# Copying the low halves of two planes in one DMA, with the high steps taken further ahead

## The edit

The low halves of planes 0 and 1, and of planes 2 and 3, are copied together: two DMAs for each pair in place of four, each twice as large, issued when the second plane of the pair has its low half. The low steps of either plane wait for the pair. TensorE's order changes: in strip A plane 2's high steps come ahead of plane 0's low steps, and in strip B both planes of a pair have their high steps before the low steps of either.

```diff
+        LOW_GROUPS = (((0, 1), (2, 3)), ((0, 1), (2, 3)))
...
+        def low_group(s, g):
+
+            return next(group for group in LOW_GROUPS[s] if g in group)
...
-            def shift_low(it, s, g):
+            def shift_low(it, s, group):
                 a, e = H_CUT[s], H_CUT[s + 1]
-                sp.wait_ge(lo_ready[s], nth(it, g))
-                sp.dma_start(h_odd[64:128, g, 1, a:e, :], h_even[0:64, g, 1, a:e, :]).then_inc(lo_shifted[s][g], 16)
-                sp.dma_start(h_odd[0:64, g, 1, a + 1:e + 1, :], h_even[64:128, g, 1, a:e, :])\
-                    .then_inc(lo_shifted[s][g], 16)
+                planes, signal = slice(group[0], group[-1] + 1), lo_shifted[s][group[0]]
+                sp.wait_ge(lo_ready[s], nth(it, group[-1]))
+                sp.dma_start(h_odd[64:128, planes, 1, a:e, :], h_even[0:64, planes, 1, a:e, :]).then_inc(signal, 16)
+                sp.dma_start(h_odd[0:64, planes, 1, a + 1:e + 1, :], h_even[64:128, planes, 1, a:e, :])\
+                    .then_inc(signal, 16)
...
                     for s in range(STRIPS):
-                        for g in range(GROUPS):
-                            shift_low(it, s, g)
+                        for group in LOW_GROUPS[s]:
+                            shift_low(it, s, group)
...
             def transposed_low(it, s, g):
                 if it > 0:
-                    pe.wait_ge(lo_shifted[s][g], it * SHIFT_DMA)
+                    pe.wait_ge(lo_shifted[s][low_group(s, g)[0]], it * SHIFT_DMA)
...
                     transposed_high(it, A, 0)
                     transposed_high(it, A, 1)
+                    transposed_high(it, A, 2)
                     transposed_low(it, A, 0)
-                    transposed_high(it, A, 2)
                     transposed_low(it, A, 1)
                     transposed_high(it, A, 3)
                     transposed_low(it, A, 2)
                     transposed_low(it, A, 3)
-                    for g in range(GROUPS):
+                    for g in (0, 2):
                         transposed_high(it, B, g)
+                        transposed_high(it, B, g + 1)
                         transposed_low(it, B, g)
+                        transposed_low(it, B, g + 1)
```

## The computation

```python
def nnmf_conv2d(x, weight, n_iterations=25, padding=1, groups=4):
    w = jnp.abs(weight)
    w = w / (w.sum(axis=(1, 2, 3), keepdims=True) + EPS)
    x = x / (x.sum(axis=1, keepdims=True) + EPS)
    N, C, H, W = x.shape                       # 8, 96, 56, 56
    h0 = jnp.full((N, O, H, W), 1.0 / O, dtype=x.dtype)
    def body(i, h):
        recon = conv_transpose2d(h, w, padding, groups)
        ratio = x / (recon + EPS)
        h = h * conv2d(ratio, w, padding, groups)
        return h / (h.sum(axis=1, keepdims=True) + EPS)
    return lax.fori_loop(0, n_iterations, body, h0)
...
x_norm = layernorm_cf(x, ln1_w, ln1_b)
x = x + nnmf_conv2d(jax.nn.relu(x_norm), w_nnmf)
xl = jnp.transpose(x, (0, 2, 3, 1))
h = layernorm_last(xl, ln2_w, ln2_b)
h = jax.nn.gelu(h @ w1 + b1, approximate=False) @ w2 + b2
return jnp.transpose(xl + h, (0, 3, 1, 2))
```

## The kernel as it stood

| what | value |
|---|---|
| time, median of 3 runs | 918.18 us |
| profiled execution, its own time | 919.54 us |
| span of the slowest core (core 0) | 917.8 us |
| spans of all cores | 910.3 to 917.8 us |
| TensorE busy | 863.0 us, 94% |
| VectorE busy | 685.6 us, 75% |
| ScalarE busy | 568.0 us, 62% |
| GpSimd busy | 487.3 us, 53% |
| copies of low halves | 384, 52.5 KB each |

### One profiled run, no edit

How to read it: one execution, slowest core, us unless ns; L and a number is a source line. 1 busy time by engine, 2 the same in 40 slices (tenths; PEclk the granted TensorE clock), 3 DMA queues, 4 the chain that set the end, 5 groups by cost and what they waited for, 6 DMA issues and landing times.

```text
span 917.8 us, 17106 instructions; the slowest of 8 cores (910.3 to 917.8 us)
## 1 busy us (share of the span) xinstructions
PE 863.0 (94%) x6536; PEld 419.1 (46%) x6536; DVE 685.6 (75%) x1328; ACT 568.0 (62%) x1064; POOL 487.3 (53%) x512
## 2 busy tenths in 40 slices
PE   7789999999999999999999999999999999999678
PEld 4435444444544544454454445444445444444234
DVE  6868777877977887797787778778778777876631
ACT  3737566756856765675675667568567656755252
POOL 2246556655755665575565566557556656754000
PEclk9999999999999999999999999999999999999799
DMA  4033112212211311221131122123113112212142
GB/s 115 9 96 73 44 39 63 56 37 53 67 40 39 73 47 41 58 64 38 44 73 44 38 63 55 37 54 71 35 40 73 47 40 59 55 40 51 71 151 77
DMA packets 58626, 52.12 MB, mean 57 GB/s; under 512 B 16208, under 2 KB 58288, under 8 KB 58416
## 3 DMA queue, kind: packets, MB, share of 16 engines
q1 hardware_dynamic: 52320, 48.32, 21.3%
q10 hardware_dynamic: 6224, 2.71, 1.2%
HBM read 6.63 MB, written 4.42 MB: 12 GB/s over the span
## 4 chain that ended last, share of the span: by engine, by line
PE 64%; DMA 9%; POOL 8%; DVE 7%; SPq 6%; ACT 3%; issue 2%; POOLq 0%; DVEq 0%
PE ps L461 34%; PE ps L420 21%; DMA h_odd<-h_even 7%; POOL h_even L372 6%; SPq L301 4%; PE ps L406 3%; PE ps L470 2%; SPq L302 2%; POOL usum L367 2%; DVE h L907 2%; DVE h L924 2%; DVE ps L921 1%; DVE ps L920 1%; PE ps L582 1%; DMA xn<-in_x_shifted_dram 1%
## 5 line engine op out<-in xcount | busy, mean ns | idle before, releaser
L461 PE MATMUL ps<-r_even,wt_c 128*64 128x392 f32 x1200 | 405.4, 493 | 5.6 <-ACT r_odd L670 3.7
L461 PE MATMUL ps<-r_odd,wt_c 128*64 128x392 f32 x1200 | 405.5, 493 | 0.0
L420 PE MATMUL ps<-h_odd,wt_t 128*64 128x392 f16 (+1 forms) x1728 | 325.7, 345 | 20.9 <-DMA h_odd<-h_even 20.6
L420 PE MATMUL ps<-h_even,wt_t 128*64 128x392 f16 (+1 forms) x1728 | 325.7, 345 | 0.0
L356 POOL TENSOR_TENSOR xseed<-xn,seed 128x392 f32<-128x392 f32 (+1 forms) x200 | 214.9, 1091 | 110.3 <-ACT seed L660 99.6
L420 PEld LDWEIGHTS ps<-h_odd,wt_t 128*64 128x64 f16 x1728 | 183.7, 109 | 156.9 <-DMA h_odd<-h_even 40.4
L461 PEld LDWEIGHTS ps<-r_even,wt_c 128*64 128x64 f32 x1200 | 162.9, 136 | 195.1 <-issue 184.6
L372 POOL TENSOR_TENSOR h_even<-h,h_even 128x392 f16<-128x392 f32 x192 | 167.9, 890 | 62.1 <-ACT h_even L680 61.6
L907 DVE TENSOR_TENSOR h<-h,ps 128x392 f32<-128x392 f32 x192 | 105.4, 560 | 111.5 <-PE ps L461 110.8
L420 PEld LDWEIGHTS ps<-h_even,wt_t 128*64 128x64 f16 x1728 | 183.7, 109 | 0.2
L461 PEld LDWEIGHTS ps<-r_odd,wt_c 128*64 128x64 f32 x1200 | 162.8, 136 | 32.2 <-issue 32.2
(11 more groups left out here) (80 smaller groups left out, 581.7 us busy)
## 6 DMA issues: line engine op xcount, KB each, us to landing
h_odd<-h_even SPq DMA_DIRECT2D x384, 52.5 KB, 2.0
r_odd<-r_even SPq DMA_DIRECT2D x100, 101.5 KB, 2.1
r_odd<-r_even SPq DMA_DIRECT2D x100, 87.0 KB, 2.2
x_res<-in_x_phases_dram SPq DMA_DIRECT2D x1, 1568.0 KB, 7.8
y_scratch<-h SPq DMA_DIRECT2D x2, 784.0 KB, 7.5
n_scratch<-xn SPq DMA_DIRECT2D x2, 784.0 KB, 5.1
m_n<-n_scratch SPq DMA_DIRECT2D x8, 147.0 KB
m_y<-y_scratch SPq DMA_DIRECT2D x8, 147.0 KB
```

The costliest lines, as they stand in the source:

```text
L420: last = pe.matmul(dst[tile:tile + 64], wt_t[:, w_part, g, kx, :, :] .rearrange("p a b -> p (a b)"), src[:, g, h_part, a:e, col:col + W], ...
L461: last = pe.matmul(dst[tile:tile + 64], wt_c[:, g, kx, :, :].rearrange("p a b -> p (a b)"), src[:, g, a:e, kx:kx + W], start=kx == 0, stop ...
```

## On the chip

Slower: a run takes 3.4% more time than it did.

The changed kernel takes 950.25 us (median of 4 runs, 948.75 to 950.40) against 917.74 us before (4 runs on the same chip, 916.77 to 918.87): a ratio of 1.0341, 95% interval 1.0326 to 1.0356. The profiled execution took 950.37 us. The range of the prediction, 900 to 920 us, missed it, and the sign was wrong.

The account below looks back on a forecast made before the run. TensorE was taken to bound the kernel. Strip B starting 0.7 us earlier, partly given back by plane 0's later ratio copy, netted 0.4 us a pass, 9 us over 24 passes: 909 us, between 900 and 920.

Parts of the forecast that it names:

- gap ahead of the first convolution: Strip B's plane 0 result comes 0.45 us later; its ratio copy, ending near 473.45, sets the convolution's start, formerly 473.83.
- strip A ends 0.7 us earlier: Strip A's copies take four issues instead of eight, ending near 464.9; strip B starts near 465.9 instead of 466.65.
- the 2.1 taken from the ratio's copies: Landing time in us assumed for strip A's doubled copies, from ratio copies of 101.5 KB; the small ones take 2.0.
- The way to slower that was named: Strip A ends no earlier, B's plane 0 1.15 us late, convolution 0.3 us later each pass: 925 us; slower's chance 0.20.
- the amount queued by SyncE in an issue of 1.39 us: In the slower case, strip A's one long issue depends on the amount queued and falls on the doubled copies too.

## Afterwards

### Why the prediction was wrong

**The main cause: the order of strip B.** The change takes the high steps of planes 0 and 1 ahead of plane 0's low steps, so that plane's result comes six steps later. Put alone into the kernel before, with every copy as it was, this order took 941.75 us against 920.77: 21 us, where the whole change lost 32.5. ScalarE, which takes up that result, stood idle 37.9 us for TensorE's results with this order alone and 65.5 us in the kernel after, where it was 5.6 us before. ScalarE, GpSimd and VectorE work through the planes in a fixed order, and all that hangs on it is late. In the kernel after, TensorE's gap ahead of the first convolution of each pass is 0.72 us, where it was 0.20; and later, in a part of the passes, it waits for the ratio copy of strip A's plane 2; the convolutions are 0.33 us longer in the mean pass. The prediction saw the gap ahead of the first convolution: it had plane 0's ratio copy set the start there. But it let an earlier end of strip A pay for it, and it did not follow the fixed order on to strip A's plane 2.

**The step that failed: strip A ends 0.7 us earlier.** The prediction took TensorE's wait for low halves to come from the number of copies in SyncE's queue: with four issues in place of eight, strip A's last copy was to land sooner and strip B to start 0.7 us sooner. Strip B starts 0.34 us later. The median landing of the doubled copies is 2.3 us, not the 2.1 taken from the ratio's copies, and in the last ten passes the second pair takes 3.4 to 4.0 us. Above all, the wait that was to be removed had another cause. With 32 more warm-up matmuls at the start and the same eight single copies, TensorE's idle time for low halves fell from 20.6 to 4.5 us and the kernel took 908.01 us against 920.55. Those matmuls leave the loop's text as it is and move the packets in which TensorE's instructions arrive. Some two of them come in each pass, 16 KB each, and in the kernels with 14 warm-up matmuls one fell among strip A's copies and delayed their issue or their landing. Fewer issues do not move it. And with the packet out of the way the pairs bring nothing: their last copy is issued 0.28 us sooner than the last single copy and lands 0.28 us more slowly, so both land 5.67 us into the pass, with six low steps behind the pair in place of three.

**What the pairs cost.** A pair cannot start until its second plane has its low half, and plane 0's result waits for both. Strip A's pairs with their order, in the kernel before, took 936.84 us (16 us lost); the order without the pairs 920.55 us (nothing); strip B's pairs with their order no more than the order alone (940.94 against 941.75 us). The two halves' losses, 20 to 21 and 16 us, overlap: together they are 32.5, so that strip B's order stands for 16 to 21 us of it and strip A's pairs for 12 to 16. With the packet out of the way, strip A's pairs still cost 21.8 us (929.82 against 908.01): strip B starts 0.40 us later, and the gap ahead of the convolutions is 0.69 us against 0.20. There VectorE's copies of high halves into `h_odd` are 32.4 us longer in all (161.8 against 129.4), as more of them run beside GpSimd's work; that this makes the gap is read from timelines and was not tried apart. In the kernel after, the same copies are 16.5 us longer than before (146.1 against 129.6); how much of that reached the time is not shown.

**The way to slower that was named.** The prediction's case for a slower kernel had strip A end no earlier and strip B's plane 0 come 1.15 us late, for 925 us, and gave slower a chance of 0.20. That is what happened, but it was priced too low: 0.3 us a pass ahead of the convolution, where the wait grew by 0.52, and nothing for the 0.34 us that strip A lost, the 0.19 us in strip B's own steps or the 0.33 us in the convolutions. The cause it gave for an unchanged end of strip A, the amount queued by SyncE in an issue of 1.39 us, is not the one that the runs show: in that stretch of the kernel before an instruction packet is under way, and with the same copies queued and the packet moved the issue takes 0.58 us. That strip A ended no earlier, as this case had it, agrees by luck.

### What to carry to other kernels

A wait for a DMA isn't always a wait for its issue: before merging copies, look at what else is in the DMA queues in that stretch, instruction packets included, and move the program a little to see whether the wait moves with it. When an engine's order is changed so that it has work while it waits, ask whose input comes later by that; a first result that three other engines process in fixed order is worth more than the filler. A doubled copy starts with its last part and releases its first part with the last.

### What the runs showed of the hardware

- The page of the kernel before lists 51 packets in the instruction queue q8, 0.84 MB, 16 KB each; with 32 more matmuls on TensorE (128 more instructions in the profile) there were 52. In the kernel after, a view of the DMA queues by the microsecond has one in 749 to 750 us:

```profile
q8 instruction: 1, 0.02, 7.5%
```

  7.5% of 16 engines in 1 us is one engine busy for 1.2 us, and the copy issued at 747.80 landed after 3.83 us, where the median is 2.3. The Trainium skill ("Runtime: NRT & Kernel Launch", Instruction fetch mechanics) says that an engine's instruction memory is refilled in 16 KiB blocks by a DMA queue and that the cost is mostly hidden. The size agrees with this trace; the cost was not hidden here: moving the packets was worth 12.5 us, or 1.3%, to the kernel before.
- A VectorE copy of 64x392 elements in 16 bits took 0.27 us, and 0.8 to 1.0 us where it ran beside GpSimd's subtraction or multiplication of two tensors; the slow copies looked at ended 0.13 to 0.14 us after GpSimd's instruction did. The Trainium skill ("SBUF — State Buffer", Who interferes with whom) says that a copy in VectorE's two-port mode and a GpSimd instruction lock each other out for a whole instruction; the rows agree with such a wait.
- Copies of 105 KB landed after 2.3 us in the median, copies of 52.5 KB after 2.0 and ratio copies of 101.5 KB after 2.1.
